# Attention with top-1 experts: where the zero fill, the expert biases, the first w2 loads and one Pool subtraction are issued

### What is the reference?

```python
B, T, D = 4, 512, 128          # x: (4, 512, 128); Q, K: (16, 64, 128); VO: (16, 128, 128)
# 8 experts, w1: (8, 128, 512), w2: (8, 512, 128), capacity = int(1.25 * 2048 / 8) = 320

def attention(x, Q, K, VO):                      # x is already normalised
    xq = einsum('btd,hrd->bthr', x, Q)
    xk = einsum('bud,hrd->buhr', x, K)
    scores = einsum('bthr,buhr->bthu', xq, xk) / sqrt(128)
    attn = softmax(scores, axis=3)
    return einsum('bthu,bud,hde->bte', attn, x, VO)

def experts(x, wg, w1, b1, w2, b2):
    tokens = x.reshape(-1, 128)
    gates = softmax(tokens @ wg)
    mask1 = one_hot(argmax(gates, -1), 8)
    pos = sum(cumsum(mask1, 0) * mask1, -1) - 1
    keep = pos < 320
    combine = gate of the chosen expert at (expert, pos), where keep
    dispatch = combine > 0
    dispatched = einsum('sec,sm->ecm', dispatch, tokens)
    h = relu(einsum('ecm,emf->ecf', dispatched, w1) + b1[:, None, :])
    expert_out = einsum('ecf,efm->ecm', h, w2) + b2[:, None, :]
    return einsum('sec,ecm->sm', combine, expert_out)

xn = layernorm(x)
out = x + attention(xn, Q, K, VO) + experts(xn, wg, w1, b1, w2, b2)
```

### What does the change do?

- The zero fill of `rows_in` is issued by Pool, behind its work on VO, and no longer by SyncE behind step 3.
- The two bias loads are issued by Pool, behind the slot indices and ahead of the scatter.
- The first two w2 loads are issued by ScalarE (ACT) behind step 3.
- Pool's subtraction for the tokens of batches 1 to 3 (`low_tokens(1, ...)`) no longer stands ahead of the scatter, but behind the w1 subtractions of the first two experts; the loop of w1 subtractions begins at the third expert.

```diff
--- before.py
+++ after.py
@@ -445,13 +445,6 @@
             sp.wait_ge(w_ok, 4)
             for k in range(2, 4):
                 one(0, k)
-            sp.wait_ge(const_step, 1)
-            sp.dma_start(rows_in[0:SLOTS, :].rearrange("(p c) m -> p c m", p=P),
-                         zeros[:, :].unsqueeze(1).to_broadcast([P, SLOTS // P, D])).then_inc(zero_ok, 16)
-            sp.dma_start(b1_raw, b1.rearrange("e (n f) -> (e n) f", f=P)).then_inc(bias_in, 16)
-            sp.dma_start(b2_sb[:, :, :], b2.rearrange("(o e) m -> o e m", o=1).to_broadcast([P, E, D])).then_inc(bias_in, 16)
-            for q in range(2):
-                load_w2(q, q)
             with sp.Fori(1, EXPERTS_AT - 1) as quad:
                 for k in range(4):
                     one(quad, k)
@@ -572,6 +565,8 @@
                     last.then_inc(signal, 1)
                     pool.wait_ge(signal, 1)
 
+            pool.dma_start(rows_in[0:SLOTS, :].rearrange("(p c) m -> p c m", p=P),
+                           zeros[:, :].unsqueeze(1).to_broadcast([P, SLOTS // P, D])).then_inc(zero_ok, 16)
             pool.wait_ge(onehot_ok, 1)
             link(pool.tensor_tensor(r3[:, 2, :, :], onehot[:, :, :], first_slot[:, :].unsqueeze(1).to_broadcast([P, TILES, E]), ALU.mult))
             fold(r1[:, 5, :], r3[:, 2, :, :])
@@ -594,7 +589,9 @@
             link(pool.tensor_tensor(r1[:, 0, :], r1[:, 0, :], r1[:, 6, :], ALU.mult))
             link(pool.tensor_tensor(r1[:, 0, :], r1[:, 0, :], spare[:, :], ALU.add))
             pool.tensor_copy(idx_in[:, :], r1[:, 0, :]).then_inc(idx_ok, 1)
-            low_tokens(1, NT, TILES)
+
+            pool.dma_start(b1_raw, b1.rearrange("e (n f) -> (e n) f", f=P)).then_inc(bias_in, 16)
+            pool.dma_start(b2_sb[:, :, :], b2.rearrange("(o e) m -> o e m", o=1).to_broadcast([P, E, D])).then_inc(bias_in, 16)
 
             pool.wait_ge(zero_ok, 16)
             pool.wait_ge(idx_ok, 3)
@@ -602,10 +599,16 @@
                 pool.indirect_dma_start(out=rows_in, out_offset=bass.IndirectOffsetOnAxis(ap=idx_in[:, t:t + 1], axis=0),
                                         in_=xn[:, t, :], in_offset=None).then_inc(scattered, 16)
 
-            with pool.Fori(0, E // 2) as i:
+            def weights_low(e, q):
+                pool.wait_ge(w1_hi_ok, e + 1)
+                pool.tensor_tensor(w1_lo[q], w1_cur[:, :], w1_hi[q].bitcast(fp32), ALU.subtract).then_inc(w1_ok, 1)
+
+            for q in range(2):
+                weights_low(q, q)
+            low_tokens(1, NT, TILES)
+            with pool.Fori(1, E // 2) as i:
                 for q in range(2):
-                    pool.wait_ge(w1_hi_ok, i * 2 + q + 1)
-                    pool.tensor_tensor(w1_lo[q], w1_cur[:, :], w1_hi[q].bitcast(fp32), ALU.subtract).then_inc(w1_ok, 1)
+                    weights_low(i * 2 + q, q)
 
             for q in range(2):
                 pool.wait_ge(eo_out[q], 32 * (E // 2))
@@ -739,6 +742,8 @@
                     act.activation(xa[:, 1:B, 0, :, :].rearrange("p b n d -> p b (n d)"),
                                    xn[:, NT:TILES, :].rearrange("p (b n) d -> p b (n d)", n=NT), ACT.Copy).then_inc(xa_hi_ok, 1)
                 elif part == "weights":
+                    for q in range(2):
+                        act.dma_start(w2_cur[q][:, :, :], w2_v[:, q, :, :]).then_inc(w2_in[q], 16)
                     weights_high(0, 0)
                 elif part == "places":
```

### Where does the old version spend its time?

The page is one execution under the profiler, slowest core; times in us unless marked ns, Lnnn a source line. Parts: engine busy times, 40 slices in busy tenths (PEclk is TensorE's granted clock), DMA queues, the critical chain, the costliest instruction groups (busy, mean ns, idle before and its releaser), DMA issues.

```text
span 565.4 us, 10543 instructions
## 1 busy us (share of the span) xinstructions
PE 525.9 (93%) x2633; PEld 436.1 (77%) x2633; DVE 468.6 (83%) x829; ACT 398.9 (71%) x682; POOL 89.9 (16%) x113
## 2 busy tenths in 40 slices
PE   3489839998999999999999999999999999999996
PEld 3367628886988888888888888888888878888884
DVE  6587937996654899999999999999999999999983
ACT  2566628885121788888888887888888888888885
POOL 6244137100220573200000010000000100000000
PEclk9688969998999999999999999999999999999999
DMA  9864496553455566555555565555555665555511
GB/s 249 197 168 113 95 238 158 136 131 95 118 157 137 133 175 168 127 128 130 130 130 130 130 164 118 125 127 126 127 126 128 156 144 130 130 130 128 111 50 31
DMA packets 64372, 76.71 MB, mean 136 GB/s; under 512 B 9152, under 2 KB 37088, under 8 KB 64352
## 3 DMA queue, kind: packets, MB, share of 16 engines
q1 hardware_dynamic: 60064, 70.17, 52.9%
q0 software_dynamic: 1664, 4.20, 2.5%
q10 hardware_dynamic: 2624, 2.11, 1.4%
HBM read 11.29 MB, written 4.72 MB: 28 GB/s over the span
## 4 chain that ended last, share of the span: by engine, by line
PE 81%; ACT 4%; DVE 4%; DMA 3%; issue 3%; SPq 3%; ACTq 1%; DVEq 0%
PE SC L1035 10%; PE M L1022 10%; PE SC L1036 10%; PE OUT L1049 9%; PE OUT L1051 9%; PE OUT L1050 9%; PE OUT L1077 9%; PE OUT L1101 2%; PE OUT L1102 2%; PE OUT L1100 2%; PE OUT L1166 2%; PE M L1166 2%; DMA q_ml<-shift_rows 2%; DVE negmax L835 1%; ACT p_hi L692 1%
## 5 line engine op out<-in xcount | busy, mean ns | idle before, releaser
L683 ACT ACTIVATE probs<-SC 128x1024 f32<-128x1024 f32 x128 | 133.6, 1044 | 83.4 <-PE SC L1036 83.4
L843 DVE TENSOR_TENSOR p_lo<-probs,p_hi 128x1024 fp32r<-128x1024 f32 x128 | 160.0, 1250 | 26.6 <-ACT p_hi L692 26.2
L835 DVE TENSOR_REDUCE negmax<-M 128x1 f32<-128x512 f32 x256 | 164.0, 682 | 7.3 <-PE M L1022 3.8
L692 ACT ACTIVATE p_hi<-SC 128x1024 fp32r<-128x1024 f32 x128 | 134.6, 1052 | 0.0
L1035 PE MATMUL SC<-q_hh,k_hl 128*128 128x512 f32 x256 | 103.0, 403 | 11.3 <-DMA q_ml<-shift_rows 11.3
L1036 PE MATMUL SC<-q_ml,k_1h 128*128 128x512 f32 x256 | 102.1, 399 | 0.0
L1049 PE MATMUL OUT<-p_hi,xa_cur 128*128 128x512 f32 x252 | 100.2, 398 | 0.0
L1051 PE MATMUL OUT<-p_lo,xa_cur 128*128 128x512 f32 x252 | 100.1, 397 | 0.0
L1050 PE MATMUL OUT<-p_hi,xa_cur 128*128 128x512 f32 x252 | 99.9, 397 | 0.0
L1022 PE MATMUL M<-k_hl,q_hh 128*128 128x512 f32 x256 | 89.4, 428 | 10.6 <-DMA k_hl<-lo_made 7.3
L676 ACT ACTIVATE y_sb<-OUT,rden 128x128 f32<-128x128 f32 x256 | 80.8, 378 | 6.6 <-DVE rden L850 6.6
(11 more groups left out here) (165 smaller groups left out, 527.8 us busy)
## 6 DMA issues: line engine op xcount, KB each, us to landing
q_hh<-hi_made SPq DMA_DIRECT2D x124, 128.0 KB, 2.3
k_hl<-hi_made SPq DMA_DIRECT2D x62, 128.0 KB, 2.3
k_hl<-lo_made SPq DMA_DIRECT2D x62, 128.0 KB, 2.4
q_ml<-lo_made SPq DMA_DIRECT2D x62, 128.0 KB, 2.4
k_1h<-hi_made SPq DMA_DIRECT2D x62, 128.0 KB, 2.3
w_cur<-W SPq DMA_DIRECT2D x60, 128.0 KB, 2.0
w_cur<-in_L_ffn_w SPq DMA_DIRECT2D x16, 256.0 KB, 2.9
xa_cur<-xa POOLq DMA_DIRECT2D x8, 256.0 KB, 3.1
```

Source lines behind the costliest of these rows:

```text
L683: act.activation(probs[half][:, :], SC[half][:, :], ACT.Exp, scale=SCALE)
L692: act.activation(p_hi[s.par][:, half * 2:half * 2 + 2, :].rearrange("p n t -> p (n t)"), SC[half][:, :], ACT.Exp, scale=SCALE).then_inc(p_ ...
L835: dve.tensor_reduce(negmax[:, j * 32:j * 32 + 1], M[j % 2], AX.X, ALU.max, negate=True).then_inc(max_ok, 1)
L843: dve.tensor_tensor(lo, probs[half][:, :], hi.bitcast(fp32), ALU.subtract).then_inc(p_lo_ok, 1)
```

### How fast was the old version?

| | before |
|---|---|
| time, median of 3 runs | 567.65 us (567.59 to 568.02) |
| the profiled execution's own time | 567.56 us |
| its span | 565.4 us |
| PE (TensorE) busy | 525.9 us, 93% |
| DVE (VectorE) busy | 468.6 us, 83% |
| ACT (ScalarE) busy | 398.9 us, 71% |
| POOL (GpSimd) busy | 89.9 us, 16% |
| granted TensorE clock, mean | 0.972 |
| line 843, `p_lo` subtraction on VectorE, 128 times | mean 1250 ns |
| PE's share of the chain that ended last | 81% |

### Did it help?

New time over old: 0.9721, so faster.

| | before | after |
|---|---|---|
| time, median | 567.84 us of 4 runs (567.59 to 568.21) | 551.12 us of 4 runs (549.45 to 556.53) |
| ratio | | 0.9721, 95% interval 0.9655 to 0.9788 |
| the profiled execution's own time | 567.56 us | 551.19 us |
| its span | 565.4 us | 549.4 us |
| mean granted clock | 0.972 | 0.986 |

The four runs after are less alike than those before: the fastest had a mean granted clock of 0.990, the slowest (556.53) one of 0.976. The kernel before spreads as widely when it is run more often (563.84 to 571.36 us in the 32 runs beside the experiments).

The account below looks back on a forecast made before the run. TensorE was taken to set the pace from about 88 us, held up twice before that. Gains of 9.3 + 1.5 + 2.4 = 13.2 us less about 2 us left 11 us: 556.5 us predicted, range 552.5 to 562.

Parts of the forecast that it names:

- The burst at step 5: At step 5, scores wait 9.3 us for shift rows issued behind SyncE's five expert transfers; moving all five issues gains 9.3 us.
- The clock behind that wait: From 80 to 90 us TensorE has a granted clock of 0.67 after the wait; 1.5 us lost, to be gained.
- Pool's subtraction beside VectorE's: At 55 us VectorE's p_lo takes 4.52 us beside Pool's xa subtraction; moving that should remove TensorE's 2.4 us wait.
- The costs given back: New costs of the moved transfers, issues and subtraction, together about 2 us, set against gains of 13.2 us.
- w2 near the shift rows: w2 (512 KB in all) leaves ACT's queue close to step 5's shift transfer; about 1 us of wait.
- the zero fill beside the first layouts: The moved zero fill runs beside the first steps' layouts; a cost of about 0.5 us.
- the subtraction beside the experts: Pool's moved subtraction runs beside the experts' hidden work on VectorE; a cost of up to 1 us.
- The other side's fear: Scatter, bias loads and w2 hold the layouts, subtraction stalls first experts 3.5 us; no gain, about 570 us; slower 0.04.

### Why the gain was larger than predicted

The prediction set gains of 13.2 us against 2 us given back, for a time of 556.5 us in a range from 552.5 us. The kernel took 551.12 us.

- **The burst at step 5: right in size, half right in cause.** The prediction saw that TensorE waited 9.3 us for the shift rows of step 5, because SyncE issued five expert transfers ahead of them and they then landed behind those, and said that moving the five would remove the wait. It did: 9.4 us were gained at that point, and the main cause of the measured outcome is that the 2.3 MB (zero fill, biases, w2) no longer meet the shift rows of step 5. With these transfers alone moved the kernel took 556.66 us against 568.23. The prediction stressed the place in SyncE's order, and that was not enough: it made the issue 5.7 us late (rows ready at 70.96 us, issued at 76.70), but with the same transfers issued by Pool near that moment (68.4 to 72.3 us, before 70.6 to 76.6), and the shift rows issued 0.8 us after they were ready, TensorE still waited 6.6 us and the time was 565.85 us. The bytes themselves have to travel at another time. The shift rows have only 3.3 us from the end of the transposition that makes them to the moment when TensorE is ready for them (74.30), and the transfer alone takes 2.3 us of them from issue to landing where no burst is ahead of it (the one issued at 127.75 us in the kernel before; at step 5 it took 6.7). With the zero fill alone in that place the wait was 2.4 us, with the other four alone 2.5, with all five 9.3. In part this is because issuing itself is slower behind the zero fill (the b1 load took 2.86 us to issue there, 0.60 without it); some 1.4 us of it stay unexplained.
- **The clock behind that wait: right.** 1.5 us were forecast from the stretch at a granted clock of 0.67, and 1.44 were gained from the scores of step 5 to the next maxima (3.18 us before, 1.74 after). The other 0.1 us up to the later wait is that wait itself, 1.95 us before and 1.82 after.
- **Pool's subtraction beside VectorE's: right in cause, too small in size.** At 55 us Pool's long subtraction for the later tokens (xa) ran beside a subtraction of VectorE (p_lo), and TensorE waited for what VectorE made next. The forecast took TensorE's listed wait, 2.4 us; 2.8 were gained there, since the wait broke eight output products of TensorE in two, which cost 0.4 us more. Behind it TensorE's two maxima waited on the late VectorE once more and took 1.10 us in place of 0.71, which is the 0.3 us of the next stretch. The cause is shown three ways. With the subtraction alone moved, that p_lo took 1.23 us in place of 4.52. With all but the subtraction changed it took 4.53 again, and the kernel 556.66 us against 551.12. With the subtraction put at 82 us another p_lo took 4.12 us and TensorE waited 1.7. Moved alone it brought the whole kernel only to 566.24 us from 568.23: in that profile Pool's next subtraction, of the first w1, came to run beside a p_lo at 97 us, held it to 2.32 us, and 1.1 us of the lead were lost again. Before and with the subtraction at 82 us VectorE ended 1.08 us behind Pool (59.86 against 58.78; 86.66 against 85.58), about the length of a whole undisturbed p_lo, so it did not run slowly but was held until Pool's operation was over. The Trainium skill, "SBUF — State Buffer", section "Who interferes with whom", states that a VectorE instruction with two SBUF inputs contends with a GpSimd instruction that reads SBUF, calls the pair of ports that they share an exclusive lock, and says that the order of issue decides who blocks. In these rows Pool started first and VectorE was held, which agrees. One row does not: with the zero fill alone put back, a p_lo is listed from 96.84 us, 0.4 us ahead of Pool's subtraction (97.26 to 98.56), and took 2.81 us.
- **The costs given back: wrong, and the largest step of the prediction that failed.** It set 2 us against the gain: w2 near the shift rows, the zero fill beside the first layouts, the subtraction beside the experts. None appeared. ScalarE reached its w2 issues at 61.5 us, 5.7 us ahead of the shift's issue at 67.24, as the earlier waits were gone, and TensorE did not wait at step 5. The zero fill, at 33 us, stretched SyncE's next q_hh issues (two in 2.09 us, before 1.10), and no wait of TensorE for them is listed. The subtraction, at 126.36, ran beside eight of VectorE's `hidden` operations that read PSUM, and these took 3.77 us together in both kernels. The other side's fear, that the scatter and the w2 loads would hold the layouts as long as the old burst did, did not come true either: TensorE was busy throughout from 60 to 70 us at a DMA share of 0.95.
- **The clock elsewhere: not in the sum.** The last 1.6 us of the profiled difference arose between the later wait for shift rows and the first expert product. All eight profiles of this study fall in two groups there, 8.93 or 8.94 us in three (the kernel after, the one with the subtraction alone moved, the one with the zero fill alone moved) and 10.53 to 10.55 in five (the kernel before among them), after waits of nearly the same length (1.68 to 1.95 us). In the windows the kernel before has a clock of 0.83 from 130 to 140 us, the kernel after 1.00 from 110 to 130. Another 0.5 us was already there ahead of the long p_lo. Why the clock falls in some executions and not in others after such a wait was not found; the spread after goes with the mean clock too (549.45 us at 0.990, 556.53 at 0.976). So part of the gain is luck: in a profile of the changed kernel with the lower clock in that stretch, the profiled time would by this estimate be 551.19 + 1.6 = 552.8 us, just inside the range that was forecast.

In sum for the profiled executions: forecast 9.3 + 1.5 + 2.4 = 13.2 us less 2.0; measured 9.4 + 1.6 + 2.8 + 0.3 at the places named, 1.6 from the clock ahead of the experts and 0.5 from the first steps, less 0.2 at the end, and none of the 2.0 given back: 16.0 us.

### What carries over to other kernels?

A small transfer on the critical path can be late when a burst of large ones is issued just ahead of it, from its own engine or, as here, from another: so look for the lull in which large transfers can go, and count the slack of the small one (here 3.3 us from ready to needed, less its own undisturbed 2.3), since two bursts that each cost 2.5 us may cost 9.3 together. When Pool has a long operation that reads SBUF, place it where VectorE reads PSUM; beside a subtraction of two SBUF tiles VectorE stood still here until Pool was done. Look again at Pool's other operations when moments shift, since one that was harmless may come to run beside such a subtraction. When costs are set against a gain, check for each whether its moment still coincides after the other waits are gone.

### What did the runs show of the hardware that was not expected?

- The issue of a DMA on SyncE's queue is not of constant length: a 16 KB load took 2.86 us to issue behind a 1280 KB one and 0.60 without it, and the 2 KB shift rows took 2.29 us to issue behind the zero fill, 0.56 in the kernel after. It happens across queues as well: with the burst in Pool's queue, SyncE's w_cur issue took 2.59 us, where 0.60 is usual.
- The block between Pool and VectorE goes both ways. In the kernel before, a Pool product of 128x16 elements took 1.24 us while VectorE's p_lo ran (53.19 to 54.37); the same form took 0.22 us a little earlier:

```profile
52.16 0.22 POOL L589 TENSOR_TENSOR rows<-rows 128x16 f32<-128x16 f32 x1
...
53.22 1.24 POOL L594 TENSOR_TENSOR rows<-rows 128x16 f32<-128x16 f32 x1
```

- After a wait of TensorE of 1.7 to 1.95 us the same work took either 8.9 or 10.5 us; the longer time goes with a lower granted clock (0.83 or 0.86 against 1.00 over 10 us), and the length of the wait did not tell which: 1.88 us led to 8.93 with the zero fill alone moved and to 10.53 with it alone put back.
